# Cross-attention of a decoder layer: head products in four row strips of the array instead of block-diagonal operands

### What does this kernel compute?

```python
x = x + self_attention(layernorm(x))
# cross-attention: 32 heads of 8, 128 queries, 128 context rows, per batch
q = rope((layernorm(x) @ Wq).reshape(16, 128, 32, 8), pos)
k, v = split(ctx @ Wkv);  k = rope(k, pos)      # ctx: 16 x 128 x 128
w = softmax(einsum('bqhd,bkhd->bhqk', q, k) / sqrt(8))
x = x + einsum('bhqk,bkhd->bqhd', w, v) @ Wout + bout
x = x + mixture_of_experts(layernorm(x))        # 16 experts, 4 a row, one shared
```

### What was edited?

Each head keeps its eight rows, and a ninth for the maxima, in one of four strips of 32 rows; Q and K of a batch lie in `qk`, and sixteen matmuls of 9 rows (8 for the scores) in float32 replace four wide ones. Each strip writes a PSUM bank of its own. The rotary pairs lie in columns (`part`), so that the rotation is two products and a subtraction and an addition; the split into high and low parts, the spreading and the loop form are gone, and the steps are written out. The gather and the normalisation serve a whole batch. Cut to the new side of the engines' programs:

```diff
@@ prepare, @block.vector
-            for half in range(2):
+            for part in range(2):
                 for k in range(KC):
-                    nc.vector.tensor_copy(g["wqB"][:, k, half, :].rearrange("p (c f h) -> p h f c", c=2, f=4),
-                                          wq_nat[:, k, P * half:P * half + P].rearrange("p (h f c) -> p h f c", h=UH, f=4)).then_inc(permuted, 1)
-                nc.vector.tensor_copy(g["wkB"][:, half, :].rearrange("p (c f h) -> p h f c", c=2, f=4),
-                                      g["wkv"][:, P * half:P * half + P].rearrange("p (h f c) -> p h f c", h=UH, f=4)).then_inc(permuted, 1)
+                    nc.vector.tensor_copy(g["wqB"][:, k, part, :].rearrange("p (i f x) -> p i f x", i=4, f=4),
+                                          wq_nat[:, k, :].rearrange("p (i x f c) -> p c i f x", i=4, x=8, f=4)[:, part]).then_inc(permuted, 1)
+                nc.vector.tensor_copy(g["wkB"][:, part, :].rearrange("p (i f x) -> p i f x", i=4, f=4),
+                                      g["wkv"][:, 0:D].rearrange("p (i x f c) -> p c i f x", i=4, x=8, f=4)[:, part]).then_inc(permuted, 1)
@@ self_attention, @block.vector
-                    for pair in range(2):
-                        src = trig[:, n // 4, 4 * (n % 4):4 * (n % 4) + 4, :].unsqueeze(3).broadcast_to([P, 4, 4, UH])
-                        nc.vector.tensor_scalar(wide[:, n % 2, :, 64 * pair:64 * pair + 64].rearrange("p b (f h) -> p b f h", h=UH), src,
-                                                -1.0 if (n // 4, pair) == (0, 0) else 1.0, None, ALU.mult).then_inc(widened, 1)
+                    for strip in range(4):
+                        src = trig[:, n // 4, 4 * (n % 4):4 * (n % 4) + 4, :].unsqueeze(3).broadcast_to([P, 4, 4, 8])
+                        nc.vector.tensor_copy(wide[:, n % 2, :, 32 * strip:32 * strip + 32].rearrange("p b (f x) -> p b f x", x=8), src).then_inc(widened, 1)
@@ cross_attention
+    NH = 2 * NB
+    SL = 4
+    GW = 8 * (HD_B + 1)
+    qk = sb("b_qk", [P, SL, 8, 2, P])
+    rot = sb("b_rot", [P, 2, 2, 2, P])
...
+    v = sb("b_v", [P, 2, 4, 2, 4, VW])
...
+    FIRST, LAST = -8, NH + 2
+    STACK = 16 * 8
+    def first_bank(i):
+        return s2[:, 0, i, :] if i < 2 else s1[:, i - 2, :]
+    def second_bank(i):
+        return s2[:, i // 2, i % 2, :]
         @block.sync
...
+                h = c + 2
+                if half(h):
+                    sp.wait_ge(mT_out, h + 1)
+                    sp.dma_start(qk[HD_B:P:32, (h // 2) % SL, 4 * (h % 2):4 * (h % 2) + 4, 0, :], mT[:, h % 2, :]).then_inc(mrow_in[h % 4], 16)
+                b = batch(c + 5)
+                if b is not None:
+                    need(sp, s2_done, 2 * (b - SL) + 2)
+                    for part in range(2):
+                        sp.wait_ge(rot_done, 2 * b + part + 1)
+                        for i in range(4):
+                            sp.dma_start(qk[32 * i + 4 * part:32 * i + 4 * part + 4, b % SL], rot[32 * i:32 * i + 32, b % 2, part]).then_inc(qk_in[b % SL], 16)
         @block.gpsimd
+            nc.gpsimd.memset(v[:], 0.0).then_inc(zeroed, 1)
+            pool.wait_ge(zeroed, 1)
+            for u in range(2):
+                last = nc.gpsimd.memset(v[:, :, :, u, :, UH * u + HD_B:UH * u + HD_B + 1], 1.0)
+            last.then_inc(init, 1)
+            nc.gpsimd.memset(qk[:, SL // 2:SL], 1.0).then_inc(init, 1)
...
+                    pool.wait_ge(cos_done, b + 1)
+                    pool.wait_ge(sin_done, b + 1)
+                    if b >= 2:
+                        pool.wait_ge(qk_in[(b - 2) % SL], STACK * ((b - 2) // SL + 1))
+                    nc.gpsimd.tensor_tensor(rot[:, b % 2, 0], by_cos[:, 0], by_sin[:, 1], ALU.subtract).then_inc(rot_done, 1)
+                    nc.gpsimd.tensor_tensor(rot[:, b % 2, 1], by_cos[:, 1], by_sin[:, 0], ALU.add).then_inc(rot_done, 1)
...
         @block.vector
...
+                    dve.wait_ge(proj_done, b + 1)
+                    need(dve, rot_done, 2 * b)
+                    for table, dst, done in ((1, by_cos, cos_done), (0, by_sin, sin_done)):
+                        nc.vector.tensor_tensor(dst[:].rearrange("p a w t -> p (a w) t"), mid[:].rearrange("p (a t) -> p a t", a=4),
+                                                g["rope"][:, table, b, :].unsqueeze(1).broadcast_to([P, 4, P]), ALU.mult).then_inc(done, 1)
...
+                h = c + 3
+                if half(h):
+                    need(dve, mT_done, h - 1)
+                    dve.wait_ge(s1_done, h + 1)
+                    nc.vector.tensor_reduce(mx[:, h % 2, 0:8], s2[:, 0].rearrange("p a (n k) -> p (a n) k", n=4), AX.X, ALU.max).then_inc(max_done, 1)
+                    nc.vector.tensor_reduce(mx[:, h % 2, 8:16], s1[:].rearrange("p a (n k) -> p (a n) k", n=4), AX.X, ALU.max).then_inc(max_done, 1)
...
         @block.scalar
+            def exps(c, u):
+                if half(c):
+                    act.wait_ge(s2_done, c + 1)
+                    need(act, pv_done, c - 1)
+                    nc.scalar.activation(pt[:, c % 2, u].rearrange("p h q -> p (h q)"), s2[:, u].rearrange("p a n -> p (a n)"),
+                                         ACT.Exp, scale=HD_B ** -0.5).then_inc(exp_done, 1)
+            for c in range(FIRST, LAST + 1):
+                exps(c, 0)
+                h = c + 2
+                if half(h):
+                    act.wait_ge(mT_done, h + 1)
+                    if h >= 2:
+                        act.wait_ge(mrow_in[(h - 2) % 4], 16 * ((h - 2) // 4 + 1))
+                    nc.scalar.copy(mT[:, h % 2, :], s1[0:UH, 0, 0:P]).then_inc(mT_out, 1)
+                exps(c, 1)
+                b = batch(c - 2)
+                if b is not None:
                     act.wait_ge(pv_done, 2 * b + 2)
                     need(act, tb_done, b)
                     nc.scalar.copy(sums[:], acc[:]).then_inc(sums_out, 1)
+                b = batch(c + 2)
+                if b is not None:
+                    act.wait_ge(vp_done, b + 1)
+                    if b == 0:
+                        act.wait_ge(init, 3)
+                    need(act, pv_done, 2 * b - 2)
+                    for u in range(2):
+                        last = nc.scalar.copy(v[:, b % 2, :, u, :, UH * u:UH * u + HD_B],
+                                              s2[:, 1, 0, 0:D].rearrange("p (i u n d) -> p u i n d", i=4, u=2, n=4)[:, u])
+                    last.then_inc(v_out, 1)
...
         @block.tensor
+            def shifted(h):
+                if not half(h):
+                    return
+                pe.wait_ge(mrow_in[h % 4], 16 * (h // 4 + 1))
+                pe.wait_ge(max_done, 2 * min(h + 2, NH - 1) + 1)
+                need(pe, exp_done, 2 * h)
+                need(pe, v_out, min((h + 1) // 2, NB - 1) + 1)
+                need(pe, xcT_done, min((h + 6) // 2, NB - 1) + 1)
+                need(pe, oT_done, (h - 4) // 2 + 1)
+                for n in range(4):
                     for i in range(4):
+                        rows = slice(32 * i, 32 * i + HD_B + 1)
+                        pair = qk[rows, (h // 2) % SL, 4 * (h % 2) + n]
+                        last = nc.tensor.matmul(second_bank(i)[:, P * n:P * n + P], pair[:, 1, :], pair[:, 0, :], start=(n == 0), stop=(n == 3))
+                last.then_inc(s2_done, 1)
+            def turn_max(h):
+                if not half(h):
+                    return
+                pe.wait_ge(max_done, 2 * h + 2)
+                nc.tensor.matmul(s1[:, 0, 0:P], mx[:, h % 2, :], g["nident"][:], start=True, stop=True).then_inc(mT_done, 1)
+            def values(h):
+                if not half(h):
+                    return
+                b, u = h // 2, h % 2
+                pe.wait_ge(exp_done, 2 * h + 2)
+                if u == 0:
+                    need(pe, o_normed, b)
+                    pe.wait_ge(v_out, b + 1)
+                for i in range(4):
+                    for n in range(4):
+                        last = nc.tensor.matmul(acc[VW * n:VW * n + VW, P * i:P * i + P], v[:, b % 2, i, u, n, :], pt[:, u, i // 2, 4 * (i % 2) + n, :],
+                                                start=(u == 0 and i == 0), stop=(u == 1 and i == 3))
+                last.then_inc(pv_done, 1)
+            def scores(h, c):
+                if not half(h):
+                    return
+                b, u = h // 2, h % 2
+                if u == 0:
+                    pe.wait_ge(qk_in[b % SL], STACK * (b // SL + 1))
+                need(pe, max_done, 2 * h)
+                need(pe, mT_out, h)
+                if half(c):
+                    pe.wait_ge(exp_done, 2 * c + 1)
+                for n in range(4):
+                    for i in range(4):
+                        pair = qk[32 * i:32 * i + HD_B, b % SL, 4 * u + n]
+                        last = nc.tensor.matmul(first_bank(i)[:, P * n:P * n + P], pair[:, 0, :], pair[:, 1, :], start=(n == 0), stop=(n == 3))
+                last.then_inc(s1_done, 1)
```

(234 more changed lines are left out.)

206 lines of the change are left out of this document (15 added, 191 removed).

### Where does the old version spend its time?

One profiled execution on the slowest core, in us unless ns is written; L12 is line 12 of the kernel. 1 busy time (PEld: TensorE's weight loads), 2 busy tenths in 40 slices (PEclk: granted clock), 3 DMA queues, 4 the chain that ended last, 5 costly groups with the idle time before them and its releaser, 6 DMA issues. The chain is left out here.

```text
span 916.7 us, 16002 instructions
## 1 busy us (share of the span) xinstructions
PE 729.5 (80%) x4672; PEld 544.2 (59%) x4687; DVE 546.0 (60%) x1200; ACT 395.4 (43%) x867; POOL 541.5 (59%) x557
## 2 busy tenths in 40 slices
PE   3687878873578888888886798578889888889976
PEld 3565656642457666666664477456556666666765
DVE  6566565642587999999964889832222221222598
ACT  0243333441267887788772732122223232333422
POOL 3455555533586888888842653446566666564644
PEclk9989898996668999999995998869999999999999
DMA  5111111100221222122203690012222222222851
GB/s 164 37 49 41 36 36 36 36 20 7 63 60 48 63 65 59 57 59 59 59 27 109 194 241 24 16 59 87 79 85 85 82 85 87 77 87 70 254 183 40
DMA packets 84335, 69.33 MB, mean 76 GB/s; under 512 B 10754, under 2 KB 78580, under 8 KB 84276
## 3 DMA queue, kind: packets, MB, share of 16 engines
q1 hardware_dynamic: 75988, 47.08, 18.0%
q0 software_dynamic: 7584, 20.72, 6.9%
q10 hardware_dynamic: 704, 0.79, 0.3%
HBM read 34.34 MB, written 14.55 MB: 53 GB/s over the span
## 5 line engine op out<-in xcount | busy, mean ns | idle before, releaser
L1571 DVE TENSOR_TENSOR routed_out<-s,routed_out 128x176 f32<-128x176 f32 x79 | 27.0, 341 | 175.0 <-ACT routed_out L1408 120.4
L1700 PE MATMUL s<-wx,routed_out 128*128 x316 | 116.5, 494 | 12.8 <-issue 7.3
L1335 POOL DMA_INDIRECT slot_rows<-stage,dest x79 | 77.9, 987 | 80.3 <-ACT stage L1414 66.6
L1301 POOL DMA_INDIRECT routed_in<-normed_rows,token x79 | 77.7, 983 | 31.0 <-issue 20.3
L1719 PE MATMUL last<-wx,routed_out 88*128 x316 | 84.5, 391 | 10.4 <-DVE routed_out L1576 7.7
L1007 PE MATMUL s<-b_k_spread,b_qst 96*128 96x512 f32 x128 | 62.9, 495 | 36.9 <-POOL b_k_spread L757 21.3
L851 DVE TENSOR_REDUCE b_mx<-s 128x4 f32<-128x512 f32 x128 | 85.3, 681 | 10.8 <-PE s L1007 9.5
L1700 PEld LDWEIGHTS s<-wx,routed_out 128*128 128x128 f32 x316 | 57.2, 201 | 35.9 <-issue 20.1
L441 DVE TENSOR_REDUCE mx<-s 128x4 f32<-128x512 f32 x64 | 43.9, 686 | 52.7 <-PE s L573 52.0
L757 POOL TENSOR_TENSOR b_k_spread<-kst,of_head 96x1024 fp32r<-96x1024 f32 x32 | 67.5, 2108 | 6.3 <-DMA kst<-b_qkhi 6.3
L1414 ACT COPY stage<-last 128x256 f32<-128x256 f32 x79 | 29.4, 372 | 91.3 <-PE last L1719 62.5
(11 more groups left out here) (280 smaller groups left out, 1953.1 us busy)
## 6 DMA issues: line engine op xcount, KB each, us to landing
wx<-slot_rows SPq DMA_DIRECT2D x16, 512.0 KB, 8.8
qs<-qhi SPq DMA_DIRECT2D x64, 64.0 KB, 2.4
b_qst<-b_qkhi SPq DMA_DIRECT2D x64, 64.0 KB, 2.1
kst<-b_qkhi SPq DMA_DIRECT2D x64, 64.0 KB, 2.2
wx<-in_w_gate SPq DMA_DIRECT2D x4, 528.0 KB
wx<-in_w_up SPq DMA_DIRECT2D x4, 528.0 KB
wx<-in_w_down SPq DMA_DIRECT2D x4, 528.0 KB
x_sb<-in_x SPq DMA_DIRECT2D x4, 512.0 KB, 6.4
```

The costliest lines, as they stand in the source:

```text
L1301: nc.gpsimd.indirect_dma_start(out=xg[:, n % RING, :], out_offset=None, in_=normed_rows[:, :], in_offset=bass.IndirectOffsetOnAxis(ap=toke ...
L1335: nc.gpsimd.indirect_dma_start(out=slot_rows[:, :], out_offset=bass.IndirectOffsetOnAxis(ap=dest[:, n:n + 1].bitcast(U32), axis=0), in_=ys ...
L1700: last = nc.tensor.matmul(s2[:, n % 2, 0, 0:2 * FE], xT[:, n % 2, P * k:P * k + P], wx[:, bass.ds(e, 1), 2 * FE * k:2 * FE * k + 2 * FE].r ...
```

### What were the times without the change?

| | before |
|---|---|
| median of 3 runs | 916.84 us (915.81 to 921.85) |
| profiled execution: its time, its span | 918.39 us, 916.7 us |
| TensorE busy, share of the span | 729.5 us, 80% |
| GpSimd busy | 541.5 us, 59% |
| VectorE busy | 546.0 us, 60% |
| ScalarE busy | 395.4 us, 43% |
| cross-attention's row maxima, first and last start | 243.2 us, 474.5 us |

### Faster or slower?

The kernel now needs 3.0% less time.

The changed kernel took 889.56 us (median of ten runs, 882.24 to 900.01) against 917.79 us before (ten runs, 908.05 to 924.15): a ratio of 0.970, 95% interval 0.965 to 0.975, or 28 us faster.

The account below looks back on a forecast made before the run. It took GpSimd's spreading as the first limit before, and afterwards a 3.8 us chain through shared banks plus each half's extras: 12.7 us a batch against 14.5, about 29 us off, plus a shorter fill, giving 884 us, between 864 and 910.

Parts of the forecast that it names:

- the first limit: Cross-attention before: TensorE waits for GpSimd's 2.13 us K product in 7.1 us of its 15.7 us idle before the score matmuls.
- the larger part of TensorE's wait: Cross-attention before: row maxima account for 8.5 us of TensorE's 15.7 us idle before the score matmuls.
- a chain through the shared PSUM banks: Cross-attention loop after: shifted scores 1.08, exponential 1.02, scores 1.08, maxima copy with hand-overs about 0.6, so 3.8 us.
- what an even or an odd half of a batch brings with it: Even half: V projection, gather, Q and K projections, ending near 6.9 us; odd: transposes, output projection, near 5.8 us.
- Sixteen small matmuls at 1.08 us: Scores and shifted scores on TensorE: sixteen full-precision matmuls in four row strips, priced like the value matmuls' four column strips.
- The prediction's rival: Score sets on TensorE: row strips do not overlap, 4.2 us a set, about 1,080 us; chance of slower overall 0.09.
- strips that overlap two by two: Score sets on TensorE: milder case, 0.9 us more a set, about 942 us; no separate chance given.
- a few microseconds from a shorter fill: Start of cross-attention: a few microseconds saved beyond the steady part's about 29 us.
- Its steady part: Cross-attention's sixteen batches: 12.7 us a batch against 14.5, about 29 us saved.

### Why was the prediction right?

**The main cause.** Making the block-diagonal operands set the pace of the kernel before. With GpSimd's products alone cut in its loop, a unit of sixteen heads went from 7.30 to 6.45 us; with all spreading cut, on GpSimd, VectorE and ScalarE, to 6.10 us, where the changed kernel has 6.11 us. Over 32 units (7.30 - 6.11) x 32 = 38 us, against 36.9 us by which cross-attention became shorter in the profiled executions. The loop form, written out by itself, changed nothing (ratio 0.9999, 0.9956 to 1.0043). The prediction had named the spreading as the first limit, and that held. It had put the larger part of TensorE's wait, 8.5 of 15.7 us, to the row maxima; with the spreading cut and the maxima left as they were, TensorE was busy for 99 of 100 us, so at that pace the maxima were no limit of their own.

**The step of each batch.** The prediction added up a chain through the shared PSUM banks for each unit: shifted scores, an exponential, scores and a copy with its hand-overs, 3.8 us, and then what an even or an odd half of a batch brings with it. It had 6.9 and 5.8 us, 12.7 a batch, against 14.5 before, so 29 us. The trace has 6.50 and 5.71 us, 12.21 a batch, against 2 x 7.30 = 14.6, so 38 us. The largest deviation is 0.4 us, in the even half: 0.24 us in the V projection, the gather and the projections (2.86 us against 3.1), and 0.16 us in the chain (3.64 against 3.8).

The size of the chain was nearly right, but one of its links was not what the prediction took it for. TensorE does not wait for the exponential: the first one of a half ends at 347.03 us, and the scores begin at 347.29, when the turning of the maxima and the value product, which the sum left out, are through. These two take 347.29 - 345.86 = 1.43 us, close to the 1.62 us that the sum had for the exponential, the copy and the hand-overs. That the two sizes agree is luck.

**Sixteen small matmuls at 1.08 us.** The prediction took the price of the four column strips of the value product for the four row strips of the scores. The trace has 1.17 us. The condition under which it would have failed, strips that do not overlap, exists in part: with the order turned to strip by strip (four matmuls of one strip, then those of the next) in the scores alone, a set of sixteen took 2.8 us at the full clock and the kernel 994.3 us; turned in both sets the kernel took 1194.1 us. The prediction's rival took 4.2 us a set and 1,080 us for strips that do not overlap, and 942 us for strips that overlap two by two; it counted the sets and not that the clock would be lower as well.

The Trainium skill, in "TensorE: Matmul & The Clock Gate", Part 3 "Packing small matmuls", says that matmuls in distinct row groups run concurrently, and gives 3.07 times for four tiles of 32 rows. The trace agrees in kind, with 2.4 times (2.8 against 1.17 us) between the two orders for eight rows in float32 with 128 columns. The runs add that the order of the program decides: the short time came with neighbours in different strips.

**What limits afterwards.** The prediction followed TensorE through the even half, and there an added matmul does cost its time: with four more gather matmuls in a batch it grew by 0.90 us, in full. TensorE's own stream sets the pace: it is busy for 58.7 of 60 us, and the exponentials wait 48.9 us for it between 300 and 420 us.

**Where it was loose.** It promised a few microseconds from a shorter fill. The fill is shorter by 3.4 us, 28.7 to 25.3 us up to the first row maximum, but two memsets of 3.5 us now stand at its head, side by side on GpSimd and VectorE, and the drain after the last maximum is longer by 4.9 us, 21.2 to 26.1 us. In the drain a row-strip set takes 2.09 us and a value product 1.94 us, at a granted clock of 0.69 between 440 and 460 us. Fill and drain together come out slightly against the change. It also named GpSimd as a wait of TensorE only; the run without GpSimd's products points to a second way, over VectorE, below.

**Luck in the total, and what stays open.** The forecast of 884 us lies between the profiled execution, 881.8 us, and the median, 889.56 us. Its steady part was too small by 9 us (29 for 38 us), and the median shows less than the trace: the medians differ by 28 us and the profiled executions by 37 us. That the total came within 6 us of the median is thus in part luck. What goes with the difference is the clock: over twelve executions of the changed kernel the span follows the mean granted clock, from 880.4 us at 0.911 to 898.2 us at 0.890, and the profiled one had 0.909 where the middle of the twelve is 0.902. Why the clock differs between executions was not found.

### What carries over to other kernels?

Price a rearranged matmul by what it takes off the engines that prepare its operands, and not by its own speed alone: here TensorE's stream broke even, with the help of a gather that now serves a whole batch, and the gain was the preparation. Put neighbours in program order in different row strips; here each strip also has a PSUM bank of its own, and no run shows what sharing one would do. The same matmuls in the other order cost 105 us when one of two sets was turned, about half of it by the longer sets and the rest with a lower clock. After such a change read again which engine the others wait for: here four added matmuls on TensorE cost their full length.

### What did the runs show of the hardware that was not expected?

GpSimd and VectorE hold each other up, one instruction at a time. In the kernel before, between 300 and 420 us, each of the sixteen casts of 128 x 16 on VectorE begins while a large GpSimd instruction runs, and ends within 0.05 us after that one's end:

```profile
367.28 1.90 POOL L757 TENSOR_TENSOR b_k_spread<-kst,of_head 96x1024 fp32r<-96x1024 f32 x1
...
367.85 1.36 DVE L891 CAST b_mxs<-b_mx 128x16 fp32r<-128x16 f32 x1
...
369.35 1.22 DVE L757 TENSOR_TENSOR b_k_spread<-kst,of_head 96x1024 fp32r<-96x1024 f32 x1
...
375.83 1.28 POOL L823 TENSOR_TENSOR b_qklo<-b_by_cos,b_qkhi 128x512 fp32r<-128x512 f32 x1
...
376.18 0.97 DVE L891 CAST b_mxs<-b_mx 128x16 fp32r<-128x16 f32 x1
```

The cast lasted 1161 ns on average, and 170 ns with GpSimd's products cut, when no large GpSimd instruction runs beside it. VectorE's own 96 x 1024 product kept its 1222 ns in both runs, but it stands behind the cast and so begins when that GpSimd instruction is over; its steady mean does not speak against the hold-up. The other way round, a GpSimd instruction on 128 x 1 elements lasted 1.59 us where that VectorE product had begun just before it, and 0.55 us where it had itself begun first. A VectorE subtraction of two inputs, which begins under GpSimd's query product, did get longer. Between 300 and 400 us, before and then with GpSimd's products cut:

```profile
L872 DVE TENSOR_TENSOR b_by_cos<-b_by_cos,b_by_sin 128x512 f32<-128x512 f32 x7 | 6.8, 967 | 0.0
```

```profile
L874 DVE TENSOR_TENSOR b_by_cos<-b_by_cos,b_by_sin 128x512 f32<-128x512 f32 x7 | 4.8, 681 | 0.0
```

The Trainium skill, "GPSIMD Engine Reference", section "Specifications", says that GpSimd shares its SBUF interfaces with VectorE, with contention for instructions in a two-port mode or with two SBUF inputs. The subtraction has two such inputs and agrees, with 967 against 681 ns; the cast has one, and no run here shows whether it runs in a two-port mode.

The granted clock was 0.51 between 260 and 400 us when all row-strip matmuls went strip by strip, and stayed between 0.50 and 0.57 from 216 to 780 us, although TensorE's records show it busy for 138.1 of 140 us. In the alternating order it was 1.00 from 300 to 420 us, at 58.7 of 60 us in the second half of that. Both kernels came to the stage alike: from self-attention at 0.99 to 1.00 (200 to 216 us), then 0.50 between 216 and 240 us, where TensorE was busy for 7.8 and 8.5 of 24 us. A high busy time in the records is thus no promise of the 2.4 GHz level.
